# Five pipelined stages in the query part, 128-row bias matmuls and a six-deep ring in the last pass

### Which function is being tuned?

```python
# x: 8 x 2048 x 256 tokens; 16 heads of 16; 64 landmarks per head and batch; 8 experts
Q, K, V = x @ Wq.T + bq, x @ Wk.T + bk, x @ Wv.T + bv       # split into heads
L = K[:, :, landmark_idx]                                   # landmarks
Phi_Q, Phi_K = exp(-dist2(Q, L) / temp), exp(-dist2(K, L) / temp)
W = exp(-dist2(L, L) / temp) + 1e-6 * eye(64)
Y = solve(W, Phi_K.T @ V)
norm = Phi_Q @ solve(W, sum(Phi_K))
attn = (Phi_Q @ Y) / maximum(norm, 1e-10)
x1 = layernorm(x + attn @ Wo.T + bo)
gate = x1 @ Wg.T + bg                                       # two best of 8, softmax of the two
ffn = sum over the two experts e of gate_w[e] * (x1 @ We[e].T + be[e])
out = layernorm(x1 + ffn)
```

### What does the change do?

The query loop now runs from p = -6 to 32 and holds five stages, each of another chunk: projection of n = p+5, distances and exponentials of q = p+3, attention of a = p+2, output projection and first normalisation of c = p+1, gates and scatter of p. `q_stack` and `y_cur` get two buffers (the second `q_stack` lies in `wel`, so the expert weights are loaded and split in the last turns, no longer in turns 1 to 6). The attention halves go to banks 4 and 3, the ranks to bank 2. The output bias, once added on GpSimd, becomes one matmul per 128 tokens with a stationary operand of 128 rows of ones; the expert bias goes from 32 rows to the same 128. Half of the first normalisation's last step moves from ScalarE to DVE. In the last pass the ring has six buffers in place of four, and terms are asked for five chunks ahead, behind the store of the chunk just done. Cut to its core:

```diff
-IN_RING, OUT_RING, SUM_RING = 3, 4, 4
+IN_RING, OUT_RING, SUM_RING = 3, 4, 6
...
+        bo_s, ones_r = sb("bo_s", [P, D], f32r), sb("ones_r", [P, P], f32r)
...
-        q_stack = sb("q_stack", [P, PAIRS, CH], f32r)
+        q_stack = [sb("q_stack0", [P, PAIRS, CH], f32r),
+                   wel[:].rearrange("p k n -> p (k n)").rearrange("p (i n) -> p i n", i=PAIRS)]
...
-        winv_sb, y_cur = sb("winv_sb", [64, H, NL]), sb("y_cur", [P, PAIRS, 64])
+        winv_sb, y_cur = sb("winv_sb", [64, H, NL]), [sb(f"y_cur{i}", [P, PAIRS, 64]) for i in range(2)]
...
-        be_raw = tile_in[:].rearrange("p t d -> p (t d)")[0:32, 0:E * D]
-        be_s, ones32 = sb("be_s", [32, E * D], f32r), sb("ones32", [32, P], f32r)
+        be_raw = tile_in[:].rearrange("p t d -> p (t d)")[:, 0:E * D]
+        be_s = q_stack[0][:, 4:8].rearrange("p a n -> p (a n)")
...
-        term_a = [phi[:, 2 * i:2 * i + 2].rearrange("p a n -> p (a n)").rearrange("p (t d) -> p t d", t=TPC)
-                  for i in range(SUM_RING)]
-        term_b = [tile_in[:].rearrange("p t d -> p (t d)")[:, 1024 * i:1024 * (i + 1)].rearrange("p (t d) -> p t d", t=TPC)
-                  for i in range(IN_RING)] + [x_tok[:]]
...
+        term_a = [four_rows(phi[:, 2 * i:2 * i + 2].rearrange("p a n -> p (a n)")) for i in range(4)] + [
+            four_rows(a[:].rearrange("p k n -> p (k n)")) for a in (x_raw[0], sq)]
+        term_b = [four_rows(tile_in[:].rearrange("p t d -> p (t d)")[:, 1024 * i:1024 * (i + 1)]) for i in range(3)] + [
+            x_tok[:]] + [four_rows(a[:].rearrange("p k n -> p (k n)")) for a in (attn, x1_T)]
...
-                    sp.dma_start(raw(pairs_of(q_stack, j)[32 * g:32 * g + 32]),
+                    sp.dma_start(raw(pairs_of(q_stack[c % 2], j)[32 * g:32 * g + 32]),
...
-                sp.wait_ge(qdist_done, PAIRS * c)
+                if absent(c):
+                    return
+                if c:
+                    sp.wait_ge(qdist_done, PAIRS * (c - 1))
...
-                if p in (1, 3):
-                    if p == 1:
-                        sp.wait_ge(qproj_done, 4)
-                    else:
+                if p in (NCH - 3, NCH - 2):
+                    k = p - (NCH - 3)
+                    if k:
                         sp.wait_ge(w_split_l, 3)
-                    k = p // 2
                     for half in range(2):
                         sp.dma_start(we_raw[half], we[k * P:(k + 1) * P, 1024 * half:1024 * (half + 1)]).then_inc(we_loaded, 16)
...
-            for p in range(NCH):
-                q = p + 2
-                if p % CPB == 0 and p // CPB + 1 < BATCH:
-                    sp.wait_ge(y_done, p // CPB + 1)
-                    load_inverse(p // CPB + 1)
-                load_rows(q)
-                store_inverses(q)
-                stack_queries_hi(q + 1)
-                stack_queries_lo(q + 1)
-                spread_inverses(q)
-                stack_query_norms(q + 1)
-                load_query_x(q + 3)
+            for p in range(-6, NCH + 1):
+                n, q, a = p + 5, p + 3, p + 2
+                stack_queries_hi(n)
+                store_inverses(a + 1)
+                if n - 1 > 0:
+                    load_query_x(n + 1)
+                spread_inverses(a + 1)
+                stack_query_norms(n)
+                stack_queries_lo(n)
+                if q > 1 and (q - 1) % CPB == 1 and not absent(q - 1 + CPB):
+                    sp.wait_ge(y_done, (q - 1) // CPB + 1)
+                    load_inverse((q - 1) // CPB + 1)
+                if a + 1 > 0:
+                    load_rows(a + 1)
...
+            for c in range(SUM_RING - 1):
                 load_terms(c)
             for c in range(NCH):
                 store(c)
-                if c + SUM_RING < NCH:
-                    load_terms(c + SUM_RING)
+                if c + SUM_RING - 1 < NCH:
+                    load_terms(c + SUM_RING - 1)
...
-            def residual(c):
-
-                if past_end(c):
-                    return
-                pool.wait_ge(xt_loaded, 16 * (c + 1))
-                for tp in range(2):
-                    two = x_tok[:, 2 * tp:2 * tp + 2]
-                    last = nc.gpsimd.tensor_tensor(two, two, rep(bo_sb[:], 1, 2), ALU.add)
-                last.then_inc(xb_ready, 1)
...
-                    for t in range(TPC):
-                        at = TPC * u + t
-                        nc.gpsimd.indirect_dma_start(
-                            out=rows_dram, out_offset=bass.IndirectOffsetOnAxis(ap=place_i[:, at:at + 1].bitcast(u32), axis=0),
-                            in_=x1[p % 2][:, t], in_offset=None).then_inc(scattered[p % 2], 16)
+                    at = TPC * u + t
+                    nc.gpsimd.indirect_dma_start(
+                        out=rows_dram, out_offset=bass.IndirectOffsetOnAxis(ap=place_i[:, at:at + 1].bitcast(u32), axis=0),
+                        in_=x1[p % 2][:, t], in_offset=None).then_inc(scattered[p % 2], 16)
 
             def scatter_pads():
 
@@ -739,23 +719,17 @@
...
-            split_lo(2, 1)
-            attn_lo(0, 0)
-            attn_lo(0, 1)
...
-            for p in range(NCH):
-                c, q = p + 1, p + 2
+            for p in range(-6, NCH + 1):
+                n, q, a, c = p + 5, p + 3, p + 2, p + 1
+                if n - 1 > 0:
+                    split_lo(n, 1)
                 ln1(c)
-                residual(q)
-                scatter(p)
-                split_lo(q + 2, 1)
-                attn_lo(q, 0)
-                attn_lo(q, 1)
+                attn_lo(a, 0)
+                attn_lo(a, 1)
+                scatter(p, 0)
+                scatter(p, 1)
+                scatter(p, 2)
+                scatter(p, 3)
...
-            for p in range(NCH):
-                c, q = p + 1, p + 2
+            for p in range(-6, NCH + 1):
+                n, q, a, c = p + 5, p + 3, p + 2, p + 1
+                q_exps(q, range(0, 2))
+                q_exps(q, range(2, 4))
+                if n - 1 > 0:
+                    query_hi(n, 1)
                 q_exps(q, range(4, 6))
-                x1_copy(p)
                 q_exps(q, range(6, 8))
+                gate_exp(p)
                 normalise_rows(c, c % 2)
-                save_logits(p)
-                queries(q + 1)
-                gate_exp(p)
-                query_hi(q + 2, 1)
-                if begins_batch(q + 1):
-                    for g in (1, 2):
-                        landmarks_of_batch((q + 1) // CPB, g)
-                q_exps(q + 1, range(0, 2))
-                attn_hi(q, 0)
-                attn_hi(q, 1)
-                if begins_batch(q + 2):
-                    landmarks_of_batch((q + 2) // CPB, 0)
-                q_exps(q + 1, range(2, 4))
+                attn_hi(a, 0)
+                attn_hi(a, 1)
+                queries(n, 0)
+                queries(n, 1)
+                if begins_batch(q + 1) and q > 0:
+                    z_landmark_major((q + 1) // CPB)
+                if q + 1 == -1:
+                    for g in range(3):
+                        landmarks_of_batch(0, g)
+                    z_landmark_major(0)
+                x1_copy(p + 1, 0)
+                x1_copy(p + 1, 1)
+                if q + 1 > 0 and (q + 1) % CPB and not absent(q + 1 + CPB):
+                    landmarks_of_batch((q + 1) // CPB + 1, (q + 1) % CPB - 1)
+                save_logits(p + 1)
                 weights_hi(p)
-                if begins_batch(q + 1):
-                    z_landmark_major((q + 1) // CPB)
...
-            def normalise(c, s, at=4):
...
-                V.tensor_tensor(attn[:, s], bank[at][:], attn[:, s], ALU.mult).then_inc(attn_ready, 1)
...
                 own.then(V.tensor_scalar(gs[:], ge[:], 1.0, None, ALU.add))
@@ -1402,8 +1371,10 @@
...
-                rank = bank[3][:, 0:(TPC + 1) * E].rearrange("p (t e) -> p t e", t=TPC + 1)
+                rank = bank[2][:, 2 * P:2 * P + (TPC + 1) * E].rearrange("p (t e) -> p t e", t=TPC + 1)
...
+                    k = p - (NCH - 3)
                     dve.wait_ge(we_loaded, 32 * (k + 1))
                     for half in range(2):
                         own_block = we_raw[half].rearrange("p (e n) -> p e n", e=4)[:, :, k * P:(k + 1) * P]
                         V.tensor_tensor(own_block, own_block, rep(ident, 1, 4), ALU.add).then_inc(own_added, 1)
-                if p in (3, 5):
-                    k = p // 2 - 1
+                    dve.wait_ge(qdist_done, PAIRS * NCH)
...
+
+            def expert_biases():
+
+                dve.wait_ge(be_loaded, 16)
+                own.then(V.tensor_copy(be_s, be_raw))
+                V.scalar_tensor_tensor(be_s, raw(be_s), cst[:, C_BES:C_BES + 1], be_raw, ALU.mult, ALU.add).then_inc(be_ready, 1)
...
+            def normalise_rows(c, at):
+
+                if absent(c):
+                    return
+                dve.wait_ge(ln1_coef, c + 1)
+                for t in range(2, TPC):
```

(217 more changed lines are left out.)

194 lines of the change are left out of this document (56 added, 138 removed).

### What did one profiled run look like?

How to read it: one execution, slowest core, us unless ns; L and a number is a source line. 1 busy time by engine, 2 the same in 40 slices (tenths; PEclk the granted TensorE clock), 3 DMA queues, 4 the chain that set the end, 5 groups by cost and what they waited for, 6 DMA issues and landing times.

```text
span 2847.8 us, 46793 instructions
## 1 busy us (share of the span) xinstructions
PE 1644.8 (58%) x17248; PEld 1247.9 (44%) x17248; DVE 1222.0 (43%) x3392; ACT 1045.6 (37%) x1891; POOL 901.1 (32%) x1001
## 2 busy tenths in 40 slices
PE   5589989974444454454544445445354699997000
PEld 2477778753323233232332323323233588886000
DVE  6587488532324244233233323333233444444443
ACT  2366566652322322322323323323232233332322
POOL 3000000001333333333233333333333666665222
PEclk8799999986666666566665666666666799999555
DMA  2868676844343433424334243342424366665666
GB/s 75 155 148 181 145 176 158 185 125 99 85 130 94 111 89 111 111 76 117 83 94 113 76 125 83 90 110 76 120 75 121 121 190 191 188 189 182 218 222 219
DMA packets 321438, 374.14 MB, mean 131 GB/s; under 512 B 73088, under 2 KB 227968, under 8 KB 320896
## 3 DMA queue, kind: packets, MB, share of 16 engines
q1 hardware_dynamic: 295680, 300.85, 41.7%
q0 software_dynamic: 25536, 70.31, 7.6%
HBM read 149.24 MB, written 96.50 MB: 86 GB/s over the span
## 4 chain that ended last, share of the span: by engine, by line
PE 38%; DMA 17%; SPq 15%; DVE 10%; ACT 9%; issue 6%; POOL 5%; ACTq 0%; POOLq 0%; DVEq 0%
DMA q_stack<-key_aug 8%; SPq L463 8%; PE bank L338 7%; DMA out<-phi 6%; PE bank L339 6%; PE bank L340 6%; PE bank L1826 4%; ACT phi L942 3%; PE bank L1921 2%; PE bank L1901 2%; SPq L486 2%; PE bank L1797 2%; PE bank L1685 2%; ACT x L964 2%; SPq L505 2%
## 5 line engine op out<-in xcount | busy, mean ns | idle before, releaser
L942 ACT ACTIVATE phi<-bank,nlt,invt 128x512 f32<-128x512 f32 x256 | 184.9, 774 | 787.8 <-PE bank L1797 787.6
L711 POOL DMA_INDIRECT rows_dram<-x,place_i x256 | 248.3, 970 | 421.6 <-DVE place_i L1414 352.9
L1838 PE MATMUL bank<-phi,y_cur 128*32 128x512 f32 x512 | 93.8, 816 | 476.3 <-DVE attn L1349 476.3
L1349 DVE TENSOR_TENSOR attn<-bank,attn 128x512 f32<-128x512 f32 x64 | 44.1, 691 | 480.4 <-DMA attn<-den_dram 416.3
L695 POOL TENSOR_TENSOR x_tok<-x_tok,bo_sb 128x512 f32<-128x512 f32 x64 | 79.6, 1265 | 534.0 <-DMA x_tok<-in_x 534.0
L1838 PEld LDWEIGHTS bank<-phi,y_cur 128*32 128x32 f32 x512 | 12.7, 123 | 495.4 <-issue 495.4
L1797 PE MATMUL bank<-q_stack,l_stack 128*128 128x512 f32 x256 | 150.2, 668 | 90.0 <-DMA q_stack<-key_aug 55.5
L804 ACT ACTIVATE phi<-bank,invt 128x512 f32<-128x512 f32 x256 | 162.5, 684 | 103.4 <-PE bank L1686 103.3
L669 POOL TENSOR_TENSOR ve<-mv,cst 128x4 f32<-128x4 f32 x64 | 28.6, 446 | 526.5 <-DVE mv L1368 366.8
L1317 DVE TENSOR_SCALAR phi<-phi,phi_max,phi_min 128x1024 f32<-128x1024 f32 x128 | 117.0, 917 | 181.5 <-ACT phi L942 181.1
L338 PE MATMUL bank<-weh,q_stack 128*128 x528 | 174.5, 331 | 0.6 <-DVE q_stack L1485 0.6
(11 more groups left out here) (230 smaller groups left out, 4825.3 us busy)
## 6 DMA issues: line engine op xcount, KB each, us to landing
tile_in<-rows_dram SPq DMA_DIRECT2D x264, 130.0 KB
x_raw<-in_xT SPq DMA_DIRECT2D x64, 512.0 KB, 5.5
q_stack<-kh SPq DMA_DIRECT2D x256, 128.0 KB, 2.4
x_tok<-in_x SPq DMA_DIRECT2D x32, 512.0 KB, 3.8
q_stack<-kl SPq DMA_DIRECT2D x128, 128.0 KB, 3.9
q_stack<-key_aug SPq DMA_DIRECT2D x128, 128.0 KB, 6.0
attn<-den_dram SPq DMA_DIRECT2D x64, 256.0 KB
phi<-terms_dram SPq DMA_DIRECT2D x32, 512.0 KB, 4.1
```

Of the source, the lines that this page charges most:

```text
L711: nc.gpsimd.indirect_dma_start(out=rows_dram, out_offset=bass.IndirectOffsetOnAxis(ap=place_i[:, at:at + 1].bitcast(u32), axis=0), in_=x1[ ...
L942: nc.scalar.activation(phi[:, i], bank[6 + i % 2][:], ACT.Exp, bias=nlt[:, c // CPB, i:i + 1], scale=invt[:]).then_inc(qexp_done, 1)
```

### What were the times without the change?

| | before |
|---|---|
| median of 3 | 2852.78 us |
| profiled execution: its time, its span | 2849.6 us, 2847.8 us |
| busy PE, PEld | 1644.8, 1247.9 us |
| busy DVE, ACT, POOL | 1222.0, 1045.6, 901.1 us |
| mean granted TensorE clock | 0.737 |

### What did the forecast say?

The prediction took latency chains to bound the query stage and PE the expert stage; 2853 - 540 (query stage) - 26 (expert bias) - 35 (last pass) + 10 (late loads) gave about 2260 us, 8 times in 10 between 2130 and 2410.

### Did it help?

New time over old: 0.7096, so faster.

The changed kernel takes 2021.98 us (median of four, 2020.45 to 2024.78) against 2850.17 us before; the ratio is 0.7096, with a 95% interval of 0.708 to 0.7112. The profiled span fell from 2847.8 to 2018.7 us.

A forecast was written before the change was run, and what follows sets the result against it.

The forecast's parts named there:

- the denominators' trip: Query stage: DVE stands 416 us before the normalisation for the spread denominators; with PE's bank 4 wait, 13 to 15 us each turn.
- filling and draining: Query stage: starting and emptying the overlapped loop was to add some 70 us to 32 turns' 928 us.
- no engine is near full: Query stage: of 1540 us PE is busy 725, DVE 519, ACT 468, POOL 537, DMA 37%; latencies make the 48 us turn.
- the restacking of the queries: Query stage: refilling the single query buffer adds a wait like the denominators' to each turn; no separate size given.
- the loop through the single phi buffer: Query stage: distances, exponentials, clamps, denominators and attention remain; DVE's 16 us plus 10 to 13 us, a turn of about 29.
- PE is clocked higher because it is denser: Query stage: PE's granted clock, 0.64 before, was to rise with denser work; no size given.
- the stage falls from 1540 to about 1000: Query stage: 32 turns make 928 us, filling and draining some 70, so minus 540 us.
- the expert weights loaded late: Drain of the query loop: weights and biases loaded there were to cost about 10 us back.
- 264 bias matmuls give 0.1 us each: Expert stage: bias matmuls of 32 rows take 380 ns, neighbours of 128 rows 279; 26 us less.
- the last pass, without the wait for a store ahead of each load: Last pass: 8 us a chunk at 66% DMA; dropping that wait was to give some 35 us.

### Why was the prediction right in direction and too small in size?

The main cause is the overlap of the query stage: from first to last exponential it fell from 1550 to 808 us, 48.6 to 25.3 us a turn, while DVE, ACT and POOL were busy over the whole span within 61 us of what they were before. No single wait was worth this. With the wait for the denominators' trip through DRAM taken out of the old kernel it took 52 us less, with the wait for the stacked queries taken out 83 us less, and with both out 356 us less (2493.6 us, 37.7 us a turn). About half of what the exponentials' stretch lost can thus be had by hiding the two trips (346 of 742 us); the rest, down to 25.3 us a turn, came only with the new stages and orders. In the old kernel without both waits a third chain showed: on GpSimd eight scatters, two splits and the low parts of the attention, 15 us, ahead of the output projection. The new order puts the low parts ahead of the scatters, and the projection one turn later. That this one reordering makes up the rest was not tried alone, so for the second half the cause is argued and not shown.

The forecast of 2260 us was 238 us too high. By the measured pieces some 118 us of this are the turn (25.3 and not 29 us), 76 the true length of the stage before, 41 the last pass and 17 the expert stage, less 12 for a longer filling and draining.

- That no engine is near full and the turn is a chain of latencies: right. The trace before had PE busy 725 us of 1540 in the stage, and the runs removed 356 us with waits alone.
- That the denominators' trip holds 13 to 15 us of each turn, and the restacking of the queries is a wait of the same kind: right that they are of a kind, wrong as a price. DVE stood 416 us for the spread, but the stack took 18 us from the square to the first distance beside it; taking out the 416 us of waiting gave 52 us and put 326 us of waiting for the stack on PE. The page of the kernel before had a sign of this. Its chain of the work that ended last names the landing and the issues of the stack first, and the spread only by its issues (line 505), not by its landing:

```profile
DMA q_stack<-key_aug 8%; SPq L463 8%; PE bank L338 7%; DMA out<-phi 6%; PE bank L339 6%; PE bank L340 6%; PE bank L1826 4%; ACT phi L942 3%; PE bank L1921 2%; PE bank L1901 2%; SPq L486 2%; PE bank L1797 2%; PE bank L1685 2%; ACT x L964 2%; SPq L505 2%
```

- That what stays in a turn is the loop through the single phi buffer, with DVE's work in it, about 29 us: this step failed. The turn took 25.3 us, and its chain ran mostly through SyncE: from ScalarE's square eight issues, a store of the denominators that SyncE waits for (4.9 us), nine more issues, and 8.0 us for the low parts to land, before ScalarE may write the single kh again. These parts make up about half of the chain between 700 and 1400 us. With the spread of the denominators moved behind the stack the turn went to 27.3 us. So stack and spread are both close to the path there; which wait holds the turn at 25.3 is not settled. The Trainium skill, DMA: Bandwidth & Descriptors, in the section on the anatomy of one DMA, says that DMA engines wait on no semaphore and that the issuing sequencer does it for them. The trace agrees: behind the store, issued at 1166.5 us, SyncE issues one more load and then nothing from 1168.1 us until the store has landed at 1171.4.
- That PE is clocked higher because it is denser: right in what was forecast. The granted clock rose from 0.64 to 0.82 of full speed, that is, more of the time at 2.4 than at 1.2 GHz, with PE busy 78% where it was 47%. No run here held the clock apart from the overlap, so the reason and its own share of the gain stay open. Its direct part is small beside 717 us: from 612 us to the first expert transpose PE was busy 764 us before and 662 us after, with the matmuls of the output bias added.
- That the stage falls from 1540 to about 1000: the stretch was also cut too short. The stage began at about 612 us, not at 700, and the exponentials ran from 625 us; the stretch to the first expert transpose was 1616 us and became 899. Predicted were 530 us less, net of the expert weights loaded late, measured 717. From the last exponential to the first transpose, with these loads, it took 26 us more (66 to 92), not 10.
- That 264 bias matmuls give 0.1 us each, 26 us in the expert stage: right in kind, wrong in size. The 0.1 us is the difference of two durations (380 and 280 ns), and matmuls overlap. By their starts each bias matmul of 32 rows cost 0.28 us more than one of 128 rows, 74 us in 264. With this change alone the old kernel took 2815.81 us, 31 us less (29 to 42), and the stage 331 us where it was 372, as in the full change (328). The Trainium skill, TensorEngine Tiling (Array Packing), Key Properties, says that changing the tiling mode drains the engine. The trace agrees so far: the bias matmul starts 0.21 us behind the product ahead of it and the next instruction 0.31 us behind the bias, where both are 0.12 us with 128 rows. PE then no longer bounds the stage: GpSimd's 264 scatters of 0.96 us and 0.30 us between them make 333 us.
- That the last pass, without the wait for a store ahead of each load, gives some 35 us: right in kind, half in size. The pass lost 76 us; with four buffers it lost 54. DMA went from 69% (2617 to 2848 us) to 96% busy, so the transfers were further from their limit before than the forecast took them to be.

### What carries over to other kernels?

When all engines are half idle, the longest wait of one engine does not price its removal: look for a second chain that runs beside it, and take both out at once in a cheap trial before you trust a sum. Compare the table of waits with the chain that ended last; here they named different trips. A turn in which each engine's program holds stages of different chunks hid both of these chains together; what was then near the path were rings through single buffers and the order in which one queue issues. Price a pipelined instruction by the distance of starts, not by its duration, and look at loads queued behind the wait for a store.

### What did the hardware show that was not expected?

A matmul of 32 rows of contraction among those of 128 rows (256 columns) lasted 100 ns longer than one of 128 rows (380 to 280 ns), and so did the product directly behind it; by their starts it cost 0.28 us of PE's time. SyncE's issue takes mostly 0.6 to 0.7 us apiece, so 17 of them and one wait for a 64 KB store to land (3.3 and 4.9 us in two turns) fill more than half of a 25 us turn. With DMA busier the landings grew longer: loads of x_tok, 512 KB each, took 7.4 us in the median after the change and 3.8 before. In the last pass six buffers drove DMA to 96% busy and 320 GB/s, from 69% and 220 GB/s with four and the store's wait.
